# Attention block on one core: the row maxima of query tile 0 share a bank with those of tile 2, small steps go to GpSimd, and the order of work is a new one

### What is the reference?

```python
xn = _layernorm(x, axis=-1)                      # x: (4, 512, 256), eps 1e-05
qkv = xn @ Wqkv.T + bqkv                         # then split into q, k, v of 16 heads
q = _rope(q); k = _rope(k)
att = jnp.einsum('bhqd,bhkd->bhqk', q, k) * scale
att = jnp.where(causal, att, -jnp.inf)
att = jax.nn.softmax(att, axis=-1)
y = jnp.einsum('bhqk,bhkd->bhqd', att, v)
s = y @ Wo.T + bo
mixed = jnp.einsum('btd,rde->bte', xn, factors) / math.sqrt(8) + bias
x = x + s * _silu(mixed)
```

### What was edited?

`MAX_CHUNKS` goes from 12 to 10. The 128 keys of a head of tile 0 are put beside the 384 keys of the same head's tile 2 in one bank; DVE takes such a pair of banks with two reductions, and only the second reports the banks as taken. `stats` on DVE ends with the moments; epsilon, power, product and sign are four dependent instructions on GpSimd. The low part of `wo_sb` is made by GpSimd, at the same place in the list. All tables of the plan are new.

```diff
-MAX_CHUNKS = 12
+MAX_CHUNKS = 10
 def max_chunk(group, c):
     h = 4 * group
     if c < 4:
-        return 3, [h + c]
+        return [(3, [h + c], 0)]
     if c < 8:
-        return 2, [h + c - 4]
-    return (1 if c < 10 else 0), [h + c % 2, h + 2 + c % 2]
+        return [(2, [h + c - 4], 0), (0, [h + c - 4], 3 * P)]
+    return [(1, [h + c % 2, h + 2 + c % 2], 0)]
...
-    (("stats", 0, -28.692), ("rstd", 0, -25.128), ("late_fill", 3, -22.596), ("fill", 0, -16.591),
+    (("stats", 0, -35.009), ("late_fill", 3, -22.829), ("rstd", 0, -21.238), ("keep_warm", 0, -14.711),
...
 def maxima_masks(pe, both):
-            count_heads = len(both[0][2])
             for half in range(SIDES):
-                for ps, tile, heads in both:
-                    width = (tile + 1) * P
-                    keys = ps[:, 0:count_heads * width].rearrange("p (h k) -> p h k", k=width)
-                    mm = masked(pe, keys[:, :, tile * P:], 1, side(heads[0]), half)
+                for ps, parts_of in both:
+                    tile, heads, col = parts_of[0]
+                    last = (len(heads) * (tile + 1) if len(parts_of) == 1 else QT) - 1
+                    diagonal = ps[:, :].rearrange("p (n k) -> p n k", k=P)[:, tile:last + 1:max(last - tile, 1), :]
+                    mm = masked(pe, diagonal, 1, side(heads[0]), half)
...
 # DVE
                     if b > 0:
                         dve.wait_ge(s_x[b % X_SLOTS], 16 * (b // X_SLOTS + (b % X_SLOTS > 0)))
+                        dve.wait_ge(s_rstd, b)
...
-                    after(last)
-                    if b > 0:
-                        dve.wait_ge(s_xn, normalised(b - 1))
-                    dve.tensor_scalar(rstd[:], moments[:, :, 1], EPS, None, ALU.add).then_inc(s_moments, 1)
-                elif kind == "centre":
-                    dve.wait_ge(s_pow, count("rstd", b))
-                    dve.scalar_tensor_tensor(out=centre[:], in0=moments[:, :, 0], scalar=-1.0, in1=rstd[:],
-                                             op0=ALU.mult, op1=ALU.mult).then_inc(s_rstd, 1)
+                    last.then_inc(s_moments, 1)
...
-                    dve.wait_ge(s_split_high, count(kind, b, i))
-                    dve.tensor_tensor(split[:, 1], raw, split[:, 0].bitcast(F32), ALU.subtract).then_inc(s_split, 1)
-                    if i == SPLITS - 1:
+                    if i < SPLITS - 1:
+                        dve.wait_ge(s_split_high, count(kind, b, i))
+                        dve.tensor_tensor(split[:, 1], raw, split[:, 0].bitcast(F32), ALU.subtract).then_inc(s_split, 1)
+                    else:
                         dve.memset(vaug[:, :, :, :, HD:HD + 1], 1.0).then_inc(s_ones, 1)
...
+                    for tile, heads, col in parts_of:
+                        final = tile == parts_of[-1][0]
...
+                            taking = dve.tensor_reduce(of_both, keys, AX_X, ALU.max)
+                            if final:
+                                taking.then_inc(taken[kind], 2)
...
 # GpSimd
                 if kind == "rstd":
                     pool.wait_ge(s_moments, b + 1)
-                    pool.tensor_tensor(rstd[:], rstd[:], minus_half[:], ALU.pow).then_inc(s_pow, 1)
+                    if b == 1:
+                        pool.wait_ge(s_first_xn, QT // 2)
+                    if b > 0:
+                        pool.wait_ge(s_xn, normalised(b - 1))
+                    after(pool.tensor_scalar(rstd[:], moments[:, :, 1], 1.0, EPS, ALU.mult, ALU.add))
+                    after(pool.tensor_tensor(rstd[:], rstd[:], minus_half[:], ALU.pow))
+                    after(pool.tensor_tensor(centre[:], moments[:, :, 0], rstd[:], ALU.mult))
+                    pool.tensor_scalar(centre[:], centre[:], -1.0, 0.0, ALU.mult, ALU.add).then_inc(s_rstd, 1)
...
+                elif kind == "split" and i == SPLITS - 1:
+                    raw, split = weight_splits[i]
+                    pool.wait_ge(s_split_high, count(kind, b, i))
+                    pool.tensor_tensor(split[:, 1], raw, split[:, 0].bitcast(F32), ALU.subtract
+                                       ).then_inc(s_last_split, 1)
```

More of the change, by code:

```diff
@@ new lines @@
+    (("stats", 0, -6.753), ("rstd", 0, -3.783), ("normalise", 0, -1.479), ("turn_x", 0, 0.740), ("turn_x", 1, 0.776),
+     ("project_vg", 0, 1.044), ("project_qk", 0, 1.089), ("project_qk", 1, 1.193), ("project_vg", 1, 1.225),
+     ("project_vg", 2, 1.299), ("rotate", 0, 1.358), ("project_qk", 2, 1.522), ("project_qk", 3, 1.543),
+     ("high", 0, 1.554), ("rotate", 1, 1.598), ("low", 0, 1.694), ("stack", 0, 1.705), ("project_vg", 3, 1.712),
+     ("bias_vg", 0, 1.759), ("stack", 1, 1.867), ("gate_tanh", 0, 1.952), ("high", 1, 2.031), ("stack", 2, 2.043),
+     ("low", 1, 2.173), ("shift", 0, 2.223), ("gate", 0, 2.292), ("stack", 3, 2.320), ("shift", 1, 3.016),
+     ("turn_y", 0, 4.363), ("turn_y", 1, 4.820), ("project_o", 0, 5.177), ("project_o", 1, 5.617),
+     ("store", 0, 12.675), ("store", 1, 13.830)),
@@ new lines @@
+    (("stats", 0, -1.348), ("rstd", 0, 0.743), ("normalise", 0, 1.650), ("turn_x", 0, 1.764), ("turn_x", 1, 1.774),
+     ("project_qk", 0, 1.960), ("project_qk", 1, 1.985), ("project_qk", 2, 2.227), ("rotate", 0, 2.228),
+     ("high", 0, 2.305), ("project_qk", 3, 2.315), ("stack", 0, 2.437), ("low", 0, 2.531), ("stack", 1, 2.635),
+     ("rotate", 1, 3.021), ("project_vg", 0, 3.042), ("high", 1, 3.097), ("project_vg", 1, 3.223),
+     ("project_vg", 2, 3.520), ("project_vg", 3, 3.563), ("low", 1, 3.580), ("bias_vg", 0, 3.581),
+     ("shift", 0, 4.264), ("stack", 2, 4.352), ("gate_tanh", 0, 4.364), ("gate", 0, 4.716), ("stack", 3, 4.751),
+     ("shift", 1, 5.306), ("turn_y", 0, 7.016), ("turn_y", 1, 7.279), ("project_o", 0, 7.661),
+     ("project_o", 1, 7.690), ("store", 0, 16.049), ("store", 1, 22.818)),
@@ new lines @@
+    (("stats", 0, 3.671), ("normalise", 0, 3.797), ("turn_x", 0, 4.076), ("turn_x", 1, 4.102),
+     ("project_qk", 0, 4.266), ("rstd", 0, 4.378), ("project_qk", 1, 4.496), ("rotate", 0, 4.646),
+     ("high", 0, 4.917), ("low", 0, 4.981), ("project_qk", 2, 5.208), ("project_qk", 3, 5.231), ("rotate", 1, 5.335),
+     ("stack", 0, 5.638), ("stack", 1, 5.850), ("high", 1, 5.894), ("project_vg", 0, 6.142),
+     ("project_vg", 1, 6.310), ("low", 1, 6.370), ("project_vg", 2, 6.657), ("shift", 0, 6.824),
+     ("project_vg", 3, 6.888), ("bias_vg", 0, 7.172), ("gate_tanh", 0, 7.342), ("shift", 1, 7.358),
+     ("turn_y", 0, 7.840), ("gate", 0, 10.780), ("stack", 2, 11.869), ("stack", 3, 14.996)))
@@ L689, in _ @@
                     if b == 0 and i == 0:
-                        pe.wait_ge(s_split, count("split", 0, 3))
+                        pe.wait_ge(s_last_split, 1)
                     if b < B - 1:
@@ new lines, in _ @@
+                    for tile, heads, col in parts_of:
+                        width, many, unit = (tile + 1) * P, len(heads), heads[0] // UH
+                        first, second = (max_column(b, h) for h in (heads[0], heads[0] + 1))
+                        found = rowmax[:, tile, unit, :]
+                        final = tile == parts_of[-1][0]
+                        if place_one < BANKS - 1:
+                            apart = second - first
+                            of_both = (found[:, first:second + 1:apart] if many == 1 else
+                                       found.rearrange("p (o n) -> p o n", n=apart)[
+                                           :, first // apart:first // apart + 2, first % apart:first % apart + many])
+                            keys = ring[:, place_one:place_one + 2, col:col + many * width]
+                            if many > 1:
+                                keys = keys.rearrange("p o (h k) -> p o h k", k=width)
+                            taking = dve.tensor_reduce(of_both, keys, AX_X, ALU.max)
+                            if final:
+                                taking.then_inc(taken[kind], 2)
+                        else:
+                            for n, column in enumerate((first, second)):
+                                keys = ring_bank((kind, b, i + n))[:, col:col + many * width].rearrange(
+                                    "p (h k) -> p h k", k=width)
+                                taking = dve.tensor_reduce(found[:, column:column + many], keys, AX_X, ALU.max)
+                                if final:
+                                    taking.then_inc(taken[kind], 1)
```

121 lines of the change are left out of this document (41 added, 80 removed).

### What does the profiler show before the change?

One profiled execution on the slowest core, in us unless ns is written; L12 is line 12 of the kernel. 1 busy time (PEld: TensorE's weight loads), 2 busy tenths in 40 slices (PEclk: granted clock), 3 DMA queues, 4 the chain that ended last, 5 costly groups with the idle time before them and its releaser, 6 DMA issues.

```text
span 235.4 us, 5723 instructions
## 1 busy us (share of the span) xinstructions
PE 219.1 (93%) x2257; PEld 146.3 (62%) x2257; DVE 170.1 (72%) x262; ACT 137.7 (58%) x268; POOL 109.1 (46%) x91
## 2 busy tenths in 40 slices
PE   6999989889979989999989999999999999899992
PEld 2478857566656555656856566658766565585562
DVE  7677999926799875776988859768975796932223
ACT  2422561457932296698525996785168558868940
POOL 7885397362930080192282800672590007029912
PEclk9999999979985899999999999999999999999999
DMA  6996504201510043034009400026034200002002
GB/s 193 348 357 169 161 25 161 89 3 63 172 37 6 3 144 126 8 105 165 4 7 247 158 3 6 3 87 219 11 111 161 93 10 0 4 6 92 0 3 89
DMA packets 15790, 21.47 MB, mean 91 GB/s; under 512 B 2068, under 2 KB 9236, under 8 KB 15764
## 3 DMA queue, kind: packets, MB, share of 16 engines
q1 hardware_dynamic: 15248, 20.06, 26.4%
q0 software_dynamic: 192, 0.52, 0.9%
q10 hardware_dynamic: 324, 0.52, 0.7%
HBM read 6.16 MB, written 2.10 MB: 35 GB/s over the span
## 4 chain that ended last, share of the span: by engine, by line
PE 74%; DVE 17%; issue 4%; ACT 3%; POOL 0%; DVEq 0%; POOLq 0%
PE ring_ps L484 16%; PE ring_ps L521 10%; DVE rowmax L835 9%; PE ring_ps L550 9%; PE ring_ps L607 8%; PE ring_ps L626 7%; PE ring_ps L502 5%; PE ring_ps L494 5%; PE ring_ps L570 3%; PE ring_ps L617 3%; PE ring_ps L676 2%; PE ring_ps L642 2%; ACT probs L942 2%; PE ring_ps L681 2%; DVE y L855 1%
## 5 line engine op out<-in xcount | busy, mean ns | idle before, releaser
L835 DVE TENSOR_REDUCE rowmax<-ring_ps 128x2 f32<-128x1024 f32 (+3 forms) x86 | 86.7, 1046 | 19.4 <-PE ring_ps L502 18.8
L942 ACT ACTIVATE probs<-ring_ps 128x512 f32<-128x512 f32 x160 | 83.7, 611 | 26.5 <-PE ring_ps L502 19.7
L521 PE MATMUL ring_ps<-stack_k,stack_q 62*128 62x512 f32 (+3 forms) x256 | 42.5, 384 | 4.8 <-DVE rowmax L835 4.1
L502 PE MATMUL ring_ps<-ident_bf,masks 64*128 64x64 bf16 (+1 forms) x704 | 39.8, 210 | 0.0
L550 PE MATMUL ring_ps<-stack_q,stack_k 64*128 64x128 f32 (+3 forms) x256 | 37.4, 361 | 1.8 <-DVE rowmax L835 1.8
L484 PE MATMUL ring_ps<-probs,vaug 128*17 128x256 f32 (+3 forms) x528 | 37.8, 426 | 0.7 <-ACT probs L942 0.7
L521 PEld LDWEIGHTS ring_ps<-stack_k,stack_q 62*128 62x128 f32 x256 | 22.9, 193 | 16.3 <-issue 8.9
L502 PEld LDWEIGHTS ring_ps<-ident_bf,masks 64*128 64x128 bf16 x704 | 20.1, 98 | 12.5 <-issue 6.7
L484 PEld LDWEIGHTS ring_ps<-probs,vaug 128*17 128x17 f32 x528 | 13.8, 97 | 21.5 <-issue 16.5
L709 POOL TENSOR_TENSOR parts<-parts,by_sin 128x512 f32<-128x512 f32 x7 | 9.0, 1281 | 39.4 <-DVE by_sin L812 39.4
L550 PEld LDWEIGHTS ring_ps<-stack_q,stack_k 64*128 64x128 f32 x256 | 21.6, 191 | 8.9 <-issue 5.3
(11 more groups left out here) (94 smaller groups left out, 283.1 us busy)
## 6 DMA issues: line engine op xcount, KB each, us to landing
stack_q<-parts SPq DMA_DIRECT2D x48, 128.0 KB, 2.6
stack_k<-parts SPq DMA_DIRECT2D x42, 128.0 KB, 2.6
probs<-factors SPq DMA_DIRECT2D x2, 1024.0 KB, 8.9
out<-result SPq DMA_DIRECT2D x8, 256.0 KB, 2.5
xbuf<-x SPq DMA_DIRECT2D x3, 512.0 KB, 8.2
xbuf<-x SPq DMA_DIRECT2D x2, 256.0 KB, 2.7
probs<-wqk SPq DMA_DIRECT2D x2, 256.0 KB, 5.1
stack_k<-parts POOLq DMA_DIRECT2D x4, 128.0 KB, 3.6
```

What stands on the lines that cost most here:

```text
L502: return pe.matmul(diagonal[:, :, half * ROWS:(half + 1) * ROWS], masks[rows, of_maxima, half, :], own, start=False, stop=(half == 1))
L521: pe.matmul(ps[:, s * width:(s + 1) * width], qk[b % 2][0][rows, h // SIDES, tile * P:(tile + 1) * P], qk[b % 2][1][rows, h // SIDES, 0:wi ...
L835: dve.tensor_reduce(of_both, keys, AX_X, ALU.max).then_inc(taken[kind], 2)
L942: act.activation(probs[:, chunk % PROB_SLOTS, :], ps[:, :], ACT.Exp, scale=float(HD) ** -0.5).then_inc(taken[kind], 1)
```

### What were the times without the change?

| what | us |
|---|---|
| median of three runs | 238.38 |
| the profiled execution's own time | 237.23 |
| its span, first to last instruction | 235.4 |
| PE busy in the span | 219.1 |
| DVE busy | 170.1 |
| ACT busy | 137.7 |
| POOL busy | 109.1 |

### Did it help?

Faster: a run takes 5.1% less time than it did.

The changed kernel takes **225.58 us** (median, 225.08 to 225.80), beside 237.99 us for the kernel before: a ratio of 0.949, interval 0.946 to 0.952. It is 5.1% faster. The forecast was 230.9 with a range down to 226.5, so the direction was right and the gain too small, by just more than the range allowed. Ratios are taken from those runs of a kernel that lie within 1.5% of its fastest, so they can differ from the quotient of the medians. The profiled execution took 225.08 us, 12.15 less than the one before.

What follows compares the result with a forecast made beforehand. PE's list was taken to bound 92.8 to 206.35 us, PE's waits on DVE and clock dips the stage before. Chunks 2.0, GpSimd 0, projection 1.4 and clock 4.1 sum to 7.5 us: 230.9 us, range 226.5 to 238.6.

Steps and rivals of the forecast that it cites:

- The moved projection and the clock: Between 47.9 and 92.8 us: projection moved into PE's wait ahead of the `shift` wins 1.4 us, fewer clock dips 4.1 us.
- The first dip and the hole: Around the `shift` at 47.9 us: filling PE's wait wins 1.4 us, and the 3.40 us at clock 0.50 going wins 1.7.
- The second: The 10.20 us at clock 0.50 before 92.8 us: half of its 4.8 us cost was counted, 2.4 us won.
- The other moved steps: All steps moved besides the projection: costed at nothing, since PE's list holds the same work.
- the same shortening only lengthens waits: Six groups before 92.8 us, where PE waits for DVE: shorter pairs from ten chunks were counted as nothing.
- Ten chunks: On PE behind the `shift` at 92.80 us: 0.20 us less for each of ten groups, 2.0 us (bounds 0 and 2.8).
- GpSimd: Small steps moved off DVE: 0.5 us won set against 0.5 us lost, sum 0, bounds -1 and +2.
- The wait of 1.2 us at the moved split: Low part of `wo_sb` on GpSimd: a possible port conflict with DVE making the stacks' low part, 1.2 us, giving 232.1.
- The clock dips longer: Rival: old dips stay and another 10.20 us at 0.50 comes where PE decides, up to 240.1 us; chance 0.14.
- GpSimd decides: Rival: GpSimd's new chain and split delay ACT's normalisation for batches 1 and 3, 1.3 us each, 233.5 us; chance 0.12.
- The clock dips as before: Rival: waits on DVE remain, so the clock's 4.1 us are missing, 235.0 us; chance 0.18.
- nothing shows: Rival: new pairs save PE nothing, DVE's added reductions use up the moved projection, the clock stays, 238 us; chance 0.12.

Runs made afterwards that it cites:

- the old order with both dips filled: Kernel before with the projection of v and gate moved ahead of the `shift` and four pairs of maxima (38 to 44) of batch 0 made twice: 232.91 us.

### Why the prediction fell short

**What bounds the kernel** was read rightly for the fourth stretch, PE's list. Ahead of it, DVE's reductions do hold PE up, but DVE is not full, as the next paragraphs show.

**The moved projection and the clock (forecast 1.4 + 4.1).** Moved projection and both dips together are worth 44.94 - 40.15 = 4.8 us in the old order, or 4.5 with the 0.33 us that the stretch ahead of it grew, close to 5.5. The first dip and the hole were sized about rightly (3.1 us forecast; 4.1 and 3.0 by the medians, 2.85 and 3.48 by the profiles, moving the projection forth and back). The second was put at 2.4; the part of it that was left after the move, 6.83 us, brought 1.6 net. Whether it was worth less than half its length because DVE decides there is not shown, as the repeated products may have taken the rest.

**The step that failed** is the pair of terms that the prediction put at nothing, each taken by itself: "The other moved steps I cost at nothing, since PE's list holds the same work", and, of ten chunks in the six groups ahead of 92.8 us, "the same shortening only lengthens waits, and I count nothing". Each held alone. The new order with twelve chunks stands at 40.46 and 40.39 us in the third stretch at the full clock, no better than the old order with both dips filled (40.15). Ten chunks in the old order raised PE's idle time there from 2.64 to 5.80 us. Together they did not hold: with both, the stretch takes 37.38 us, 2.8 to 3.1 us less than the first three, and DVE's idle time in it is 4.55 us in place of 7.18 to 7.64, at equal work (32.70 to 33.28 us of DVE busy) and an equal clock. In the fourth stretch PE's idle time fell by 1.6 us, where either part alone had raised it (to 3.95 and 6.09). I had read the waits on DVE as a sign that DVE was full. It was not, in the kernel before:

```profile
47.86:92.80 44.94, 42.30 (x424) 26.94 (x424) 33.06 (x43) 25.10 (x48) 17.14 (x12) 0.85 0.21 71
```

It idled 11.9 of 44.94 us there, and the prediction looked at its busy share inside the dip alone. With the earlier trace rows I should have set the idle time of DVE's own groups beside them.

**Ten chunks (forecast 2.0).** The pair was priced rightly (0.44 to 0.54 measured, 0.46 to 0.53 forecast), and so were the two reductions (948 and 413 ns). The sum was not: by themselves the chunks give about 0.15 us for a group, 1.5 us for ten, and in the old order the kernel became slower. The gain of the fourth stretch, 4.15 us, is about 1.5 from the chunks, 1.6 from waits, and the rest mostly the two pairs that stand earlier now. The range ended too early because its low end took in the clock, the moved projection and the pairs, but no other waits.

**GpSimd (forecast 0, bounds -1 and +2)** was right within its bounds, and the prices of the four steps were right: 0.2, 1.03, 0.2 and 0.2 us. The gain where the small steps no longer hold DVE was sized low (0.6 us forecast, about 1.5 in the profiles); at the start there is a small loss.

```profile
23.66 0.19 POOL L1019 TENSOR_SCALAR rstd<-moments 128x4 f32<-128x4 f32 x1
23.94 1.04 POOL L1020 TENSOR_TENSOR rstd<-rstd,minus_half 128x4 f32<-128x4 f32 x1
25.06 0.20 POOL L1021 TENSOR_TENSOR centre<-moments,rstd 128x4 f32<-128x4 f32 x1
25.35 0.19 POOL L1022 TENSOR_SCALAR centre<-centre 128x4 f32<-128x4 f32 x1
```

For batch 3 ACT waited 0.37 us for the sign in the changed kernel, not over 1. The wait of 1.2 us at the moved split did not come: it took 1.31 us on GpSimd at 22.26, beside DVE steps of 0.69 to 0.75 us that are within 0.01 us of those with the split on DVE (0.68 to 0.74). The Trainium skill, page "SBUF — State Buffer", section "SBUF: two separate sides", which spoke against the split, names two SBUF inputs as one condition for VectorE; the steps beside the split read one of theirs from PSUM, so the trace does not contradict it. The low part of the stacks, with which I had let the split collide, ended at 22.23 us, just ahead of it. Of the two held-up rows that the prediction set beside this condition, only L780 has two SBUF inputs. L777 has one, and in the earlier trace rows it ended at 31.73 us, just behind a clearing on GpSimd, which reads nothing (30.76 to 31.70):

```profile
30.76 0.94 POOL L428 MEMSET stack_k<- 128x1024 f32 x1
```

So that row is not a case of the condition as the prediction gave it.

**The rivals.** "The clock dips longer" is not why ten chunks were slower in the old order: alone they were slower with the same 13.65 us at the lower level, and the 20.5 us with GpSimd stand in the longest of four runs. Its premise, that PE with ten chunks has more waits there, held in that order and not in the new one. "GpSimd decides" shows at the start alone: the chain that ended last runs through GpSimd from the split at 22.26 to 29.8 us, and the split there costs 0.44 us up to the first `shift` (28.13 against 27.69 us from the start of the work). ACT waits 3.30 us for the sign of batch 1, but 4.14 for DVE's with all steps back on DVE. "The clock dips as before" and "nothing shows" did not come.

**The start.** The 0.44 us gained there are not the change's: the work began 0.71 us earlier in the profiled execution, by chance, and took 0.27 longer up to the first `shift`.

What stays open: which of the moved steps closes DVE's holes, and why only with ten chunks. The projection was tried alone; the others move together.

### What carries over to other kernels?

Where two engines wait for each other, read the idle time of both: an engine that is waited for may itself be idle, and then steps and their order, changed together, can win more than the prices of the steps say. A list of joined or ordered steps is fitted to the number and size of the steps; change one without the other and a real saving can turn into a loss, so neither half may be judged alone. Where a dip of the clock stands behind a hole, try moving real work into the hole: here one moved projection took the dip away, and moving it back brought the dip again.

### What did the runs show of the hardware that was not expected?

The same wait does not always bring a dip. With the small steps on GpSimd in the old order the first `shift` of the half waited as long as in the earlier trace rows, 1.19 us, yet the clock stayed up behind it, and only the second dip came:

```profile
47.40 0.60 PE L642 MATMUL ring_ps<-ident,rowmax 128*4 128x128 f32 x4 [1.19 <-DVE rowmax L830]
```

```profile
47.40:50.80 3.40, 3.40 (x33) 2.56 (x34) 0.68 (x1) 1.00 (x3) 2.80 (x3) 1.00 0.01 2
66.70:76.90 10.20, 9.82 (x59) 6.44 (x60) 8.86 (x11) 1.18 (x2) 0.00 (x0) 0.50 0.01 5
```

The kernel before varies between 235.0 and 239.3 us over all its runs, with mean granted clocks of 0.929 to 0.978; the changed one, which has no such stretch in its profile, between 225.1 and 225.8, with 0.997 to 1.000. The Trainium skill, page "TensorE: Matmul & The Clock Gate", section "A second HAM failure mode: psum-queue depth-cycling", says that brief idling between groups makes the clock swing. That the dips went when the waits were filled agrees with it; the equal wait with and without a dip, and the full clock over the fourth stretch of the new order alone, where PE idled 6.09 us, show that waits of this kind are not sufficient.
